# Two sets of sequences in the routed expert layer, a reordered first phase, and the attention's max rows sent from ScalarE

## The edit

Phase 1: the router's small products, spread over both halves of the first shared expert's products, are all put into the second half, and the wait for the counts of the sequence before moves there. VectorE computes the rows of a sequence before it normalises the one after the next. The low part of the second shared expert's activations goes from GpSimd to VectorE; the first one's now stands behind the enlisting on GpSimd.

Phases 2 and 3: the sequences form two sets with lists and slot tables of their own. Each set has 36 pairs, 72 in all. Beside the second set's pairs, from its sixth on and at every second pair, one unit of the first set's results is loaded and added; the other 16 units are added behind the last pair.

Attention: ScalarE issues the transfer of the max row, half a step behind the copy that makes it, which itself moves half a step ahead; SyncE keeps the writes and loads alone.

```diff
+WAVES, WAVE_START = 2, 5
...
-    ROOM = ALL_TILES * P + P
-    N_SLOTS = TOP_K * ALL_TILES + EXPERTS
-    PAIRS = N_SLOTS // 2
+    WAVE_TILES = ALL_TILES // WAVES
+    ROOM = WAVE_TILES * P + P
+    WAVE_ROWS = EXPERTS * (ROOM + P)
+    N_SLOTS = TOP_K * WAVE_TILES + EXPERTS
+    WAVE_PAIRS = N_SLOTS // 2
+    PAIRS = WAVES * WAVE_PAIRS
...
+        WAVE_UNITS = UNITS // WAVES
         def results_of_pair(i):
             return results_written[i % YS_RING], 32 * (i // YS_RING + 1)
+        def unit_at(i):
+            w, n = i // WAVE_PAIRS, i % WAVE_PAIRS - WAVE_START
+            if 0 < w < WAVES and n >= 0 and n % 2 == 0 and n // 2 < WAVE_UNITS:
+                return (w - 1) * WAVE_UNITS + n // 2
+            return None
...
+                def load_rows(i):
                     if i >= XT_RING:
                         sp.wait_ge(t2_ready, i - XT_RING + 1)
                         sp.wait_ge(ids_ready, i - XT_RING + 1)
                     for j in range(2):
                         n = 2 * i + j
-                        first = sp.value_load(slot_row_i[0:1, n:n + 1], min_val=0, max_val=EXPERTS * (ROOM + P) - P)
+                        first = sp.value_load(slot_row_i[0:1, n:n + 1], min_val=0, max_val=WAVES * WAVE_ROWS - P)
                         sp.dma_start(rows_in[:, i % XT_RING, j, :], lists[bass.ds(first, P), :]).then_inc(
                             rows_in_loaded[i % XT_RING], 16)
-                by_lane = results[0:DUMMY, :].rearrange("(p n c) d -> p n c d", p=P, c=TOP_K)
-                for i in range(PAIRS - YS_RING, PAIRS):
-                    sp.wait_ge(*results_of_pair(i))
-                if out is not None:
-                    rows = out.rearrange("(n p) d -> p n d", p=P)
-                for u in range(UNITS):
+                def load_results(u):
+                    w = u // WAVE_UNITS
+                    if u % WAVE_UNITS == 0:
+                        for i in range((w + 1) * WAVE_PAIRS - YS_RING, (w + 1) * WAVE_PAIRS):
+                            sp.wait_ge(*results_of_pair(i))
                     if u >= YB_RING:
                         sp.wait_ge(added, u - YB_RING + 1)
                     sp.dma_start(as_f32(result_buffers[u % YB_RING][:, :, :]).rearrange("p k t -> p (k t)"),
                                  by_lane[:, 2 * u:2 * u + 2, :, :].rearrange("p n c d -> p (n c d)")).then_inc(
                         results_loaded[u % YB_RING], 16)
-                    if out is not None and u >= YB_RING and (u - YB_RING) % 2 == 1:
+                    if out is not None and u >= YB_RING and u % 2:
                         tiles = slice((u - YB_RING - 1) * 2, (u - YB_RING + 1) * 2)
                         sp.dma_start(rows[:, tiles, :], core.x[:, tiles, :]).then_inc(stored, 16)
+                sp.wait_ge(slots_ready, WAVES)
+                for i in range(PAIRS):
+                    load_rows(i)
+                    if unit_at(i + 1) is not None:
+                        load_results(unit_at(i + 1))
+                for u in range(UNITS - WAVE_UNITS, UNITS):
+                    load_results(u)
...
-                        if e == 0:
-                            pe.wait_ge(counts_read, b)
...
-                                if e == 0:
-                                    for _ in range(1 if n < 8 else 2):
+                                if e == 0 and i == 1:
+                                    if b and n == 0:
+                                        pe.wait_ge(counts_read, b)
+                                    for _ in range(2 if n < 4 else 3):
...
-                def act_low(b, e):
-                    pool.wait_ge(high_ready, 2 * b + e + 1)
-                    slot = 2 * (b % 2) + e
-                    nc.gpsimd.tensor_tensor(al[:, slot, :], act_f[:, e, :], as_f32(ah[:, slot, :]),
-                                            ALU.subtract).then_inc(low_ready, 1)
+                def act_low(b):
+                    pool.wait_ge(high_ready, 2 * b + 1)
+                    slot = 2 * (b % 2)
+                    nc.gpsimd.tensor_tensor(al[:, slot, :], act_f[:, 0, :], as_f32(ah[:, slot, :]),
+                                            ALU.subtract).then_inc(low_ready[0], 1)
...
                 for b in range(B):
-                    act_low(b, 0)
                     if b:
                         enlist(b - 1)
-                    act_low(b, 1)
+                    act_low(b)
                 enlist(B - 1)
...
+                def act_low(b):
+                    dve.wait_ge(high_ready, 2 * b + 2)
+                    slot = 2 * (b % 2) + 1
+                    v.tensor_tensor(al[:, slot, :], act_f[:, 1, :], as_f32(ah[:, slot, :]),
+                                    ALU.subtract).then_inc(low_ready[1], 1)
...
+                def tables(w):
+                    at = slice(w * N_SLOTS, (w + 1) * N_SLOTS)
+                    v.tensor_scalar(run_i[:, w, :], run[:, :], float(w * WAVE_ROWS), None, ALU.add).then_inc(run_ready, 1)
...
                 normalise(0)
                 low(0)
                 dve.wait_ge(rb_loaded, 16)
                 for b in range(B):
                     if b:
                         product(b - 1, 1)
+                        rows(b - 1)
+                        act_low(b - 1)
                     if b + 1 < B:
                         normalise(b + 1)
-                    if b:
-                        rows(b - 1)
+                    if b and b % (B // WAVES) == 0:
+                        tables(b // (B // WAVES) - 1)
                     if b >= 2:
                         add_shared(b - 2, 1)
                     product(b, 0)
...
                         low(b + 1)
                 product(B - 1, 1)
                 rows(B - 1)
+                act_low(B - 1)
                 add_shared(B - 2, 1)
...
+                tables(WAVES - 1)
...
+                def add_results(u):
+                    dve.wait_ge(results_loaded[u % YB_RING], 16 * (u // YB_RING + 1))
+                    got = as_f32(result_buffers[u % YB_RING][:, :, :]).rearrange("p k t -> p (k t)").rearrange(
+                        "p (n c d) -> p n c d", n=2, c=TOP_K)
+                    for c in range(TOP_K):
+                        if c:
+                            dve.wait_ge(half_added, u + 1)
+                        for t in range(2):
+                            n = 2 * u + t
+                            op = v.scalar_tensor_tensor(core.x[:, n, :], got[:, t, c, :], gates[:, n, c:c + 1],
+                                                        core.x[:, n, :], ALU.mult, ALU.add)
+                        op.then_inc((half_added, added)[c], 1)
+                    if out is None and u % 2:
+                        stats.take(dve, u // 2, lambda: dve.wait_ge(added, u + 1))
...
-                        stats.take(dve, u // 2, lambda: dve.wait_ge(added, u + 1))
+                    if unit_at(i) is not None:
+                        add_results(unit_at(i))
+                for u in range(UNITS - WAVE_UNITS, UNITS):
+                    add_results(u)
...
-                max_row(0, 0)
                 def body(b, before, more):
-                    max_row(b, 1)
-                    if more:
-                        for x in range(2):
-                            write(b + 1, 0, x, False)
-                    max_row(b, 2)
-                    if more:
-                        for x in range(2):
-                            write(b + 1, 0, x, True)
-                        load(b + 1, 0)
-                        load(b + 1, 1)
-                    max_row(b, 3)
-                    if more:
-                        for low in (False, True):
-                            for x in range(2):
-                                write(b + 1, 1, x, low)
-                        load(b + 1, 2)
-                        max_row(b + 1, 0)
-                        load(b + 1, 3)
+                    for m in range(KT):
+                        if more:
+                            for low in (False, True):
+                                for x in range(2):
+                                    write(b + 1, m, x, low)
+                            load(b + 1, 2 * m)
+                            load(b + 1, 2 * m + 1)
...
+                def max_row(b, g):
+                    act.wait_ge(nmt_ready, b * GROUPS + g + 1)
+                    hold(act, row_turns)
+                    places = slice(place(g, 0), place(g, 0) + 2)
+                    for half in range(2):
+                        row, of = 64 * half + STACK, slice(half * 2 * TILES, (half + 1) * 2 * TILES)
+                        act.dma_start(as_f32(qs[row:row + 1, g // 2, places, :]),
+                                      as_f32(nmt[of, g % 2, :])).then_inc(rowed[g], 16)
...
-                            if st % TILES == 2 and t == 0:
-                                if st - 1 + TILES < STEPS:
-                                    max_copy(b, st // TILES + 1)
```

(139 more changed lines are left out.)

10 lines of the change are left out of this document (removed).

## The computation

```python
x = x + 0.5 * ffn(ln(x)); x = x + gla(ln(x)); x = x + 0.5 * ffn(ln(x))
x = x + 0.5 * moe(ln(x))          # moe0
x = x + attention(ln(x), ...)     # 16 heads of 16, softmax over 512 keys
x = x + 0.5 * moe(ln(x))          # moe1

def moe(x):                       # 8192 tokens, 8 routed and 2 shared experts
    logits = xf @ router_w + router_b
    topk_vals, topk_idx = top_k(logits, 2)
    gates = softmax(scatter(topk_vals))                # the others are 0
    routed = sum_e gates[:, e] * (silu(xf @ w1[e]) * (xf @ w3[e])) @ w2[e]
    shared = sum_s (silu(xf @ sw1[s]) * (xf @ sw3[s])) @ sw2[s]
    return routed + shared
```

## Where the time went without the edit

| what | us |
|---|---|
| median of 3 runs (4054.49 to 4057.51) | 4055.28 |
| the profiled execution, its own time | 4069.08 |
| its span in the trace | 4067.3 |
| PE busy / DVE busy / ACT busy / POOL busy | 3094.8 / 2478.4 / 1704.1 / 1564.5 |
| q1 (transfers described in advance) | 204.71 MB |
| q0 (indirect transfers of POOL) | 69.76 MB |

### Profiler output for the unedited kernel

The page is one execution under the profiler, slowest core; times in us unless marked ns, Lnnn a source line. Parts: engine busy times, 40 slices in busy tenths (PEclk is TensorE's granted clock), DMA queues, the critical chain, the costliest instruction groups (busy, mean ns, idle before and its releaser), DMA issues. The chain is left out here.

```text
span 4067.3 us, 73679 instructions
## 1 busy us (share of the span) xinstructions
PE 3094.8 (76%) x24796; PEld 2326.5 (57%) x24796; DVE 2478.4 (61%) x5047; ACT 1704.1 (42%) x2711; POOL 1564.5 (38%) x1380
## 2 busy tenths in 40 slices
PE   6998788886999566679417888888888875667892
PEld 4887677775888455579412333343333334556791
DVE  5665677776676444455656767666666644444566
ACT  2444344443455222246204555555555543222461
POOL 2555222221566344456312333333333322444561
PEclk9999899998999666689757999999999986666896
DMA  3000000000000111146533233332332302111568
GB/s 105 0 0 10 6 0 0 0 0 1 1 0 0 60 42 42 42 129 189 183 116 84 77 94 79 91 88 74 89 93 69 94 25 71 42 43 43 160 192 285
DMA packets 163468, 276.45 MB, mean 68 GB/s; under 512 B 28752, under 2 KB 100832, under 8 KB 163312
## 3 DMA queue, kind: packets, MB, share of 16 engines
q1 hardware_dynamic: 137968, 204.71, 18.2%
q0 software_dynamic: 25344, 69.76, 5.0%
HBM read 141.15 MB, written 132.71 MB: 67 GB/s over the span
## 5 line engine op out<-in xcount | busy, mean ns | idle before, releaser
L1898 DVE TENSOR_REDUCE neg_max_sb<-s_ps 128x2 f32<-128x1024 f32 x512 | 627.6, 1226 | 383.3 <-PE s_ps L1628 377.8
L1804 ACT ACTIVATE prob_sb<-s_ps 128x1024 f32<-128x1024 f32 x512 | 524.8, 1025 | 507.5 <-PE s_ps L1642 502.2
L1539 POOL TENSOR_TENSOR prob_sb<-prob_sb,band_sb 128x520 f32<-128x520 f32 (+1 forms) x256 | 284.9, 1113 | 728.6 <-ACT prob_sb L1804 728.6
L533 POOL TENSOR_TENSOR f_sq_lo_sb<-f_sq_sb,f_sq_hi_sb 128x512 fp32r<-128x512 f32 x256 | 329.2, 1294 | 349.7 <-ACT f_sq_hi_sb L508 349.6
L884 PE MATMUL moe_h_ps<-xnT_hi_sb,w13h_sb 128*128 128x512 f32 x256 | 150.9, 590 | 238.4 <-DVE run_sb L1192 234.4
L1628 PE MATMUL s_ps<-k_stack_sb,q_stack_sb 48*128 48x512 f32 x1024 | 249.0, 482 | 107.4 <-DMA k_stack_sb<-qk_scratch 53.6
L1130 POOL DMA_INDIRECT moe_results<-m_rows_sb,result_id_sb x272 | 260.8, 959 | 154.4 <-DVE result_id_sb L1281 100.5
L1665 PE MATMUL pv_ps<-prob_sb,v_ones_sb 128*32 128x512 f32 x2048 | 292.9, 646 | 1.4 <-POOL prob_sb L1539 1.3
L1642 PE MATMUL s_ps<-q_stack_sb,k_stack_sb 64*128 64x512 f32 x1024 | 267.0, 518 | 33.4 <-ACT prob_sb L1804 33.0
L1642 PEld LDWEIGHTS s_ps<-q_stack_sb,k_stack_sb 64*128 64x128 f32 x1024 | 99.4, 191 | 328.0 <-ACT prob_sb L1804 201.6
L503 ACT ACTIVATE f_relu_sb<-ffn_hp_ps 128x512 f32<-128x512 f32 x256 | 153.4, 599 | 314.7 <-PE ffn_hp_ps L456 314.1
(11 more groups left out here) (353 smaller groups left out, 8964.7 us busy)
## 6 DMA issues: line engine op xcount, KB each, us to landing
m_rows_sb<-moe_lists SPq DMA_DIRECT2D x272, 130.0 KB
qk_scratch<-qk_hi_sb SPq DMA_DIRECT2D x128, 256.0 KB
q_stack_sb<-qk_scratch SPq DMA_DIRECT2D x128, 192.0 KB, 3.6
k_stack_sb<-qk_scratch SPq DMA_DIRECT2D x128, 192.0 KB, 4.6
xnT_hi_sb<-moe_results SPq DMA_DIRECT2D x32, 512.0 KB, 3.8
xnT_lo_sb<-moe_results SPq DMA_DIRECT2D x32, 512.0 KB, 5.1
qk_scratch<-qk_lo_sb SPq DMA_DIRECT2D x64, 256.0 KB
x_resident_sb<-x SPq DMA_DIRECT2D x4, 2048.0 KB, 17.8
```

The source lines that it names most:

```text
L533: nc.gpsimd.tensor_tensor(sql[:, j, :], sq[:, j % 2, :], as_f32(sqh[:, j, :]), ALU.subtract).then_inc(low_ready, 1)
L1539: nc.gpsimd.tensor_tensor(pr, pr, bcast(band[:, off:off + hi - lo].unsqueeze(1), [P, GH, hi - lo]), ALU.mult).then_inc(band_done, 1)
L1804: nc.scalar.activation(prob[:, kt, pair(t), :], s2p[:, :, :], ACT.Exp).then_inc(exp_done, 1)
L1898: nc.vector.tensor_reduce(nm[:, g % 2, pair(t), qt], s1p[:, :, :], AXIS_X, ALU.max, negate=True).then_inc(max_done, 1)
```

## A guess before measuring

Phase 1 of both MoE layers was taken as bound by a ring of waits, not an engine: 4055 - 280 (period) - 20 (last enlisting) - 14 (phases 2 and 3) - 15 (attention) = 3726 us, 8 in 10 between 3640 and 3850.

## Measured

Change in run time: -9.8%.

The changed kernel takes 3658.24 us (3657.35 to 3661.60, four runs) against 4056.40 us (4054.49 to 4059.76), a ratio of 0.9019 with a 95% interval of 0.9004 to 0.9035: 398 us less.

What follows compares the result with a forecast made beforehand.

Steps and rivals of the forecast that it cites:

- ring of waits: Phase 1 of both MoE layers: normalising, rows, first product, low part and enlisting wait on each other, 25.5 us a period.
- the new period: Phase 1 of both MoE layers: about 15.5 us a sequence once the waits are cut, a loop over ScalarE and VectorE.
- 8.4 us between the two products: Phase 1: time from the end of the first expert's product to that of the second, taken from the earlier trace.
- 6 to 8 us for the rest: Phase 1: estimate for counts, the half of the products with the router, silu and product.
- 280 + 20: Phase 1, both layers: 280 us from 10 us saved over some 14 periods, 20 us from an earlier last enlisting.
- The 20: End of phase 1: the last enlisting starts about 10 us earlier per layer, 20 us in all.
- 32 us saved in the tail: MoE tail, each layer: 15 units take 30 us there, so 16 units fewer save 32 us.
- four more pairs: Phase 2, bound by TensorE at 2.75 us a pair: the added pairs cost 11 us per layer.
- stretched ones: Phase 2, pairs beside which results are added: transfers and VectorE's adds give back 14 us a layer.
- 7 us net: Phases 2 and 3: saving left in each layer after the costs of the pairs, 14 us in all.
- 14 us by the forecast: Phases 2 and 3: net saving from splitting the sequences into two sets, both layers together.
- an issue order of SyncE that is free of the max rows: Attention: may save 15 us of the 53.6 us that TensorE waits for the k stacks.

## Afterwards

### Why the prediction was right, and which of its steps missed

**The main cause.** Phase 1 of the two MoE layers got 348 us shorter in sum (417.8 and 418.9 us before, 246.2 and 242.7 after), while the whole kernel got 398 us shorter, and the two new orders carry most of it: with VectorE's normalising ahead of the rows and GpSimd's low part ahead of the enlisting again, and all else as changed, the kernel took 3919.1 us, 261 more than the 3658.2 of the change, and phase 1 took 375.6 and 372.7 us. The kernel before had a ring of waits of 25.5 us a sequence in which no engine was full: VectorE's normalising waited for the landed enlisting, and VectorE was busy for 10.5 of 30 us. Afterwards a sequence takes 12.3 to 12.5 us and VectorE is busy for 26.4 of 30. The forecast of 3726 us, with 3640 to 3850 us as its range, had this mechanism right.

**The size of the period: mis-sized.** The forecast took 15.5 us for the new period, 8.4 us between the two products as before and 6 to 8 us for the rest. The trace after has 7.1 us between the ends of the first and the second expert's product (3195.19 and 3202.32) and 5.1 us from there to the next first product (3207.39). The two parts fell short for different reasons.

In the first part, TensorE runs the last products of the expert before and the transposes. They ended 3.0 us after the first expert's product before (3516.12 to 3519.12) and 1.8 us after it now (3195.19 to 3196.97), with single products 0.21 us apart before and 0.12 now:

```profile
3517.55 1.57 PE L856 MATMUL moe_tp_ps<-identity_sb,m_rows_sb 128*128 128x128 f32 x8
```

```profile
3195.93 1.04 PE L887 MATMUL moe_tp_ps<-identity_sb,m_rows_sb 128*128 128x128 f32 x8
```

From there to the end of the second product it is 5.4 us in both traces. ScalarE works through most of that stretch, with two table loads of 1.28 us each, and TensorE already ran fast in it before. So the faster clock is worth the 1.2 us at the start of this part, and no more of it.

In the second part the first expert's products with the router took 8.5 us before (3506.32 to 3514.78) and take 4.5 now (3201.17 to 3205.63). They end early enough that TensorE is no longer what is waited for: VectorE has no idle time in the 5.1 us, which it fills with the rows, the low part, the normalising, the adding and the product. The granted clock was between 0.61 and 0.67 in two windows of the old ring and is 0.99 now, near its full 2.4 GHz. The period of the changed kernel is thus set mostly by ScalarE in the first part and by VectorE in the second, where the forecast had TensorE's half of the products in the second part.

Phase 1 saved 348 us where 280 + 20 were forecast. The 20, for a last enlisting that starts about 10 us earlier in each layer, fits the traces: from the last normalising to the first transpose of phase 2 it was 55.4 and 55.6 us before, and 43.5 and 44.5 after. The rest of the difference lies in the period, some 13 us shorter where 10 were forecast.

**What each order does.** GpSimd's order alone put back gave 3771.9 us: the wait of the normalising for the landed enlisting was there again, with a period of 16.6 us. VectorE's order alone put back gave 3788.9 us and 17.1 us, but with no wait for a landing: the counts reached TensorE late and GpSimd idled 5.9 us ahead of each enlisting. The forecast told one ring; there were two loops through the same steps, and either alone costs some 4 to 5 us a sequence of the 10 that both together cost. By the times 114 + 131 = 245 us, of the 261 for both. These are single runs.

**The router's new place** was not priced by itself in the forecast. Put back alone it costs 21 us (ratio 0.9071 against 0.9019), with TensorE's clock still at 1.00; with both orders back and the router in its new place the clock was 0.69. So it is not where the router's products stand that holds the clock. Beside the old orders the new place may be worth more: with both orders back the period was 22.4 us and not 25.5, and phase 1 still 88 us shorter in sum than before. The second low part, moved to VectorE, is in that too, and no run separates the two.

**Phases 2 and 3: the net came out near only in sum.** Forecast for each layer were 32 us saved in the tail against 11 us for four more pairs and 14 us for stretched ones, 7 us net. Measured were 13.5 us in moe0 and 1.8 in moe1. In moe1 the part from the last pair's products to the end fell from 81.2 to 46.3 us, 34.9 less, and the pairs grew from 195.3 to 228.4 us, 33.1 more: 11 for the four pairs, by the forecast's 2.75 us each, and 22 for the stretch. The stretch was sized at 14. Of the 22, TensorE stood still for 5.4 us at once, when SyncE, which issues all these loads in one order, waited 6.9 us for the last results of the first set to land. Beside the second set the DMA share is 0.88 to 0.90 where plain pairs have 0.65, and a load of rows takes 3.4 to 5.0 us on the chain where it took 2.1. In moe0 the pairs, from their first transpose to their last, grew by 29.3 us (187.9 to 217.2), and what follows up to attention's first maximum fell by 42.8 (161.8 to 119.0): VectorE also takes the statistics for the next layer in that tail and was busy for 27.8 of 30 us in it before, so 16 units fewer save more there than in moe1's tail, from which both layers had been priced.

The forecast left out the slot table that the first set needs in the middle of phase 1: one normalising to the next takes 19.6 us there instead of 12.3 (3254.76 to 3274.37). With one set instead of two the ratio was 0.9040 (0.9025 to 0.9056) against 0.9019 (0.9004 to 0.9035): the two sets, 14 us by the forecast, are worth between nothing and some 17 us by the times. By the stages of the traces they are worth nothing (12.8 us won, 12.7 lost), but the one trace with one set was 7.7 us faster than the median of its kernel. How much the two sets are worth stays open in this range.

**Attention: the step that missed.** The forecast expected 15 us from an issue order of SyncE that is free of the max rows, taken out of the 53.6 us that TensorE waited for the k stacks. Attention got 44.7 us shorter, and that wait stayed, 57.3 us. What went was another one, which the forecast did not have: TensorE's output transposes waited 64.9 us for ScalarE's copy of the transposed maxima, 62 times. Part of it came back as a longer wait for ScalarE's probabilities, 48.3 us after 33.0. The change also moves this copy half a step earlier, and with that alone in the old attention, SyncE's old order kept, attention took 1198.3 us and the kernel the same ratio as the whole change, 0.9020. The forecast had taken the longest single wait of TensorE in attention; this one was shorter each time and larger in sum.

### What to carry to other kernels

Where no engine of a stage is full, follow one buffer all the way round through every queue that it passes, and ask of each step in the ring whether it must stand ahead of the next; two swaps of neighbours saved 6% of this kernel. Price the stage that is left by the clock that it will have, and then ask which engine's own work is longest between two steps of the new loop: here it was VectorE's and ScalarE's, no longer TensorE's. Work put beside a full stage is not free: look at what the DMA share will be in sum, what one small load then costs, and what stands behind a wait in the same issuing queue. Take the sum of all waits on an engine before choosing the one to be explained.

### What the runs showed of the hardware

- Closing the gaps brought TensorE's clock back. A window of the old ring had TensorE busy for 21.67 of 30 us at a granted clock of 0.61, between its levels of 1.2 and 2.4 GHz; the changed kernel has it busy for 27.69 us at 0.99. With both orders put back it was busy for 20.76 us at 0.69.
- A small VectorE instruction stretches beside one of GpSimd. The masking of rows (L1225, 128x64, two tensors of SBUF in) has a mean of 215 ns before and with both orders back, and 694 ns after the change, where GpSimd's low part falls beside it. In the timeline it ends with that part:

```profile
3202.22 1.31 POOL L1141 TENSOR_TENSOR m_act_lo_sb<-m_act_sb,m_act_hi_sb 128x512 fp32r<-128x512 f32 x1
```

```profile
3202.54 1.08 DVE L1225 TENSOR_TENSOR placed_sb<-at_place_sb,row_at_sb 128x64 f32<-128x64 f32 x1
```

  GpSimd's ends at 3203.53 and VectorE's at 3203.62. The Trainium skill, page "SBUF — State Buffer", section "SBUF: two separate sides", says that a VectorE instruction with two SBUF inputs and a GpSimd instruction that reads SBUF contend for one shared pair of ports, which the first to start holds for the whole instruction. The trace agrees: 1.08 us for an instruction that takes 0.21 us alone. It costs about 0.5 us of each 12.4 us sequence, but is not new: in the old order the same part of GpSimd fell beside another VectorE instruction with two inputs in SBUF (notless_sb, 128x256), whose mean was 1383 ns before and 557 ns after. In sum the two instructions took 1.60 us a sequence before and take 1.25 now.
- A switch of ScalarE's table costs its load and nothing visible beside it: before, an instruction ended at 3520.23, the load ran from 3520.25 to 3521.53, and the next instruction started at 3521.54.
- The load of rows for a pair took 2.1 us at the start of phase 2 (DMA share 0.43 in the window 3370 to 3400), and 3.4 to 5.0 us at 0.88 to 0.90.
